# MLP stage, groups 1 to 15: normalised rows turned on VectorE and by on-chip transfers instead of on TensorE

**Profiler page.** One profiled execution on the slowest core, in us unless ns is written; L12 is line 12 of the kernel. 1 busy time (PEld: TensorE's weight loads), 2 busy tenths in 40 slices (PEclk: granted clock), 3 DMA queues, 4 the chain that ended last, 5 costly groups with the idle time before them and its releaser, 6 DMA issues.

```text
span 1732.2 us, 38236 instructions
## 1 busy us (share of the span) xinstructions
PE 1716.3 (99%) x15355; PEld 1498.5 (87%) x15355; DVE 1128.8 (65%) x2746; ACT 641.7 (37%) x1255; POOL 91.1 (5%) x68
## 2 busy tenths in 40 slices
PE   9999999999999999999999999999999999999999
PEld 7888888888888888888768999999999999999998
DVE  5888888888888888888775444544544444554443
ACT  3554555444544545454452222222212222222221
POOL 3000000000001000000000000000000000000000
PEclk9999999999999999999999999999999999999999
DMA  6111111111111101110411111011111101111100
GB/s 177 40 41 38 40 58 58 39 54 36 43 58 39 58 36 39 58 55 22 147 56 55 55 56 55 22 45 42 54 54 54 42 30 36 54 54 54 55 19 19
DMA packets 66844, 88.92 MB, mean 51 GB/s; under 512 B 12066, under 2 KB 66340, under 8 KB 66788
## 3 DMA queue, kind: packets, MB, share of 16 engines
q1 hardware_dynamic: 64880, 87.63, 15.0%
q0 software_dynamic: 560, 0.29, 0.1%
q10 hardware_dynamic: 1348, 0.21, 0.1%
HBM read 50.37 MB, written 37.75 MB: 51 GB/s over the span
## 4 chain that ended last, share of the span: by engine, by line
PE 98%; DVE 2%; ACT 0%; issue 0%; DVEq 0%; ACTq 0%
PE bank L1418 30%; PE bank L319 23%; PE bank L465 23%; PE bank L1614 3%; PE bank L1513 2%; PE bank L1642 2%; PE bank L1587 2%; PE bank L1470 1%; PE bank L1625 1%; PE bank L1445 1%; PE bank L307 1%; PE bank L1526 1%; PE bank L1575 1%; PE bank L1650 1%; PE bank L1556 1%; PE bank L1564 1%
## 5 line engine op out<-in xcount | busy, mean ns | idle before, releaser
L465 PE MATMUL bank<-w2s,hid 128*128 128x384 f32 x2304 | 437.1, 338 | 1.2 <-DVE hid L334 1.2
L465 PEld LDWEIGHTS bank<-w2s,hid 128*128 128x128 f32 x2304 | 404.4, 188 | 14.9 <-DVE hid L334 2.0
L395 ACT ACTIVATE kT<-bank,hb 128x512 f32<-128x512 f32 x192 | 132.3, 689 | 629.1 <-PE bank L319 622.6
L332 DVE CAST hid<-kT 128x512 fp32r<-128x512 f32 x192 | 82.1, 427 | 412.7 <-ACT kT L395 411.9
L319 PE MATMUL bank<-nht,w1s 128*128 128x512 f32 x864 | 216.8, 395 | 0.6 <-DVE nht L298 0.6
L319 PEld LDWEIGHTS bank<-nht,w1s 128*128 128x128 f32 x864 | 160.4, 188 | 31.5 <-DVE nht L298 1.0
L319 PE MATMUL bank<-wk,w1s 128*128 128x512 f32 x576 | 149.5, 394 | 0.0
L334 DVE TENSOR_TENSOR hid<-kT,hid 128x512 fp32r<-128x512 f32 x192 | 133.0, 693 | 6.6
L319 PEld LDWEIGHTS bank<-wk,w1s 128*128 128x128 f32 x576 | 106.6, 187 | 17.5
L1418 PE MATMUL bank<-w3t,xt 128*128 128x384 f32 x576 | 119.2, 352 | 0.0
L1418 PEld LDWEIGHTS bank<-w3t,xt 128*128 128x128 f32 x576 | 99.2, 188 | 13.1 <-issue 7.6
(11 more groups left out here) (289 smaller groups left out, 2318.4 us busy)
## 6 DMA issues: line engine op xcount, KB each, us to landing
x_in<-in_x SPq DMA_DIRECT2D x16, 768.0 KB, 4.6
x_scratch<-x SPq DMA_DIRECT2D x16, 768.0 KB, 3.6
x<-x_scratch SPq DMA_DIRECT2D x16, 768.0 KB, 6.1
h_scratch<-y_sb SPq DMA_DIRECT2D x15, 768.0 KB, 3.6
hid<-h_scratch SPq DMA_DIRECT2D x15, 768.0 KB, 4.5
out<-y_sb SPq DMA_DIRECT2D x15, 768.0 KB, 3.6
w_raw<-in_L_ffn_W SPq DMA_DIRECT2D x3, 768.0 KB, 7.7
w_raw<-in_L_ffn_W SPq DMA_DIRECT2D x4, 576.0 KB, 10.6
```

What stands on the lines that cost most here:

```text
L332: nc.vector.tensor_copy(HID[0][:, m % R3, :], hid_f[:, m % R3, :]).then_inc(mlp["h_hi"], 1)
L395: nc.scalar.activation(hid_f[:, m % R3, :], bank[4 + m % 2][:, :], ACT.Gelu, bias=hb[:, m:m + 1]).then_inc(mlp["gelu_done"], 1)
L465: mm = nc.tensor.matmul(bank[t][:, 0:D], HID[a][:, k % R3, ts], W2S[b][:, k, :], start=(k == 0 and i == 0), stop=(k == FC - 1 and i == 2))
```

**Timings so far.**

| what | value |
|---|---|
| median of three runs | 1734.65 us |
| the profiled execution: its own time | 1734.45 us |
| the profiled execution: its span, first to last instruction | 1732.2 us |
| TensorE busy, share of the span | 99% |
| VectorE busy | 65% |
| ScalarE busy | 37% |
| granted TensorE clock, mean | 0.999 |

**Task.**

```python
h = hidden_states + merged
n2 = _ln(h, g2, b2)                   # (h - mean) * rsqrt(var + 1e-5) * g2 + b2, rows of 384
ffn = gelu(n2 @ W1 + bf1, approximate=False) @ W2 + bf2      # 384 -> 1536 -> 384
return h + ffn
```

**Modification.** For groups 1 to 15 TensorE's transposes are gone. Instead:

1. SyncE loads the next group's `h` a second time, in another order of rows, straight into `n2` (`load_by_block`): four transfers of 32 partitions. Partition 32a+i holds in its four slots t the rows 128a+32t+i. The plain load of `h` stays, for the residual.
2. VectorE takes the statistics from that copy, in step 3 instead of 5, and scales it in place, in step 4 instead of 7.
3. Behind the scaling, still in step 4, VectorE turns 32x32 blocks (`flip_blocks`): four instructions of 128 x 384 from `n2` to `flipped` (the memory of `U`, free in this stage).
4. SyncE moves the blocks to the partitions where they belong (`move`): 16 transfers inside SBUF, 32 partitions x 3 x 128 elements each (48 KB, in runs of 512 bytes), to `turned_rows` (the memory of `WV`, `WQ` and `WO`, which for that are now one tensor).
5. ScalarE's `turned_high` in steps 8 to 10 waits for all 16 and reads `turned_rows` in SBUF instead of a bank.

```diff
--- before.py
+++ after.py
@@ -81,6 +81,7 @@
     adj_g = tiles(adj.rearrange("b n d -> (b n) d"))
     out_g = tiles(out.rearrange("b n d -> (b n) d"))
     x1_g, h_g = tiles(x1_d), tiles(h_d)
+    h_blocks = h_d.rearrange("(g a t i) d -> g i a t d", a=T, t=T, i=P // T)
     chunks = lambda w: w.rearrange("(c p) n -> p c n", p=P)
     column = lambda v: v.rearrange("(c p) -> p c", p=P)
     row = lambda v: v.rearrange("(a n) -> a n", a=1)
@@ -104,9 +105,8 @@
         iota = cst[:, o:o + K]
         WMR = [sb(f"wmr{i}", [P, C, WM], F32R) for i in range(2)]
         WK = [sb(f"wk{i}", [P, C, D], F32R) for i in range(2)]
-        WV = sb("wv", [P, C, D])
-        WQ = sb("wq", [P, C, D])
-        WO = sb("wo", [P, C, D])
+        WVQO = sb("wvqo", [P, 3, C, D])
+        WV, WQ, WO = (WVQO[:, i, :, :] for i in range(3))
 
         names = ("gb1", "gb2", "gb3", "g1", "b1", "bq", "bk", "bv", "wr", "cT", "bqT", "bkT", "bvT")
         cols = sb("cols", [P, len(names), C])
@@ -214,12 +214,17 @@
         h_in, x1_in, n2, NT2, res, o_sb = hid, x1, v_sb, NHT, nh, y_sb[:, :, 0:D]
         hid_f = kT[:, :].rearrange("p (r n) -> p r n", r=R3)
         y_f = q_blk[:, :, :].rearrange("p b s -> p (b s)")[:, 0:C * GT].rearrange("p (c n) -> p c n", c=C)
+        SQ = 32
+        EB = D // SQ
+        flipped = U[:, :, :, :, :].rearrange("p c h b k -> p (c h b k)")[:, 0:T * D].rearrange("p (e n) -> p e n", e=EB)
+        turned_rows = WVQO[:, :, :, :].rearrange("p w c n -> p (w c n)")[:, 0:C * GT].rearrange("p (c n) -> p c n", c=C)
+        MOVES, BY_TILE = 16 * T * T, 16 * T
         mlp_stats, mlp_mv, mlp_var, mlp_rstd = stats, mv, small[:, X_VAR, :], small[:, X_RSTD, :]
 
         h_stored, h_ready = sem("h_stored"), sem("h_ready")
 
         mlp = {n: sem("mlp_" + n) for n in ("h_loaded x1_loaded stat_step var_ready rstd_ready n2_ready res_step res_ready n2t_mm n2t_taken n2t_hi "
-                                   "n2t_lo h_mm gelu_done h_hi h_lo out_mm out_tile out_taken stored "
+                                   "hp_loaded n2x n2x_moved n2t_lo h_mm gelu_done h_hi h_lo out_mm out_tile out_taken stored "
                                    "small_loaded w1_loaded0 w1_loaded1 w1_loaded2 w1_hi w1_lo "
                                    "w2_loaded0 w2_loaded1 w2_loaded2 w2_loaded3 w2_hi w2_lo").split()}
         mlp_small = [(hb[:, :], column(bf1)), (g2c[:, :], column(g2)), (b2c[:, :], column(b2)),
@@ -230,11 +235,17 @@
         def rows_in(g):
             return res if isinstance(g, int) and g == 0 else h_in
 
+        def stat_rows(g):
+            return res if isinstance(g, int) and g == 0 else n2
+
         def normalise(dve, g):
 
-            dve.wait_ge(mlp["h_loaded"], g * 16 + 16)
+            if isinstance(g, int) and g == 0:
+                dve.wait_ge(mlp["h_loaded"], 16)
+            else:
+                dve.wait_ge(mlp["hp_loaded"], g * BY_TILE)
             for t in range(T):
-                ins = nc.vector.bn_stats(mlp_stats[:, t, :], rows_in(g)[:, t, :])
+                ins = nc.vector.bn_stats(mlp_stats[:, t, :], stat_rows(g)[:, t, :])
             ins.then_inc(mlp["stat_step"], 1)
             dve.wait_ge(mlp["stat_step"], g * 2 + 1)
             nc.vector.tensor_copy(order[:, :], mlp_stats[:, 0, 0:1])
@@ -247,12 +258,20 @@
         def scale_rows(dve, g):
 
 
-            dve.wait_ge(mlp["n2t_mm"], g * C)
             dve.wait_ge(mlp["rstd_ready"], g + 1)
             for t in range(T):
-                ins = nc.vector.tensor_scalar(n2[:, t, :], rows_in(g)[:, t, :], mlp_mv[:, t, 0:1], mlp_rstd[:, t:t + 1],
+                ins = nc.vector.tensor_scalar(n2[:, t, :], stat_rows(g)[:, t, :], mlp_mv[:, t, 0:1], mlp_rstd[:, t:t + 1],
                                               ALU.subtract, ALU.mult)
             ins.then_inc(mlp["n2_ready"], 1)
+
+        def flip_blocks(dve, g):
+
+            dve.wait_ge(mlp["n2_ready"], g + 1)
+            if not (isinstance(g, int) and g == 1):
+                dve.wait_ge(mlp["n2x_moved"], (g - 1) * MOVES)
+            for t in range(T):
+                ins = nc.vector.transpose(flipped[:, :, t * SQ:(t + 1) * SQ], n2[:, t, :].rearrange("p (e i) -> p e i", e=EB))
+            ins.then_inc(mlp["n2x"], 1)
 
         def power(pool, g):
 
@@ -287,8 +306,13 @@
 
             if not (isinstance(g, int) and g == 0):
                 act.wait_ge(mlp["n2t_lo"], g * C - C + c + 1)
-            act.wait_ge(mlp["n2t_mm"], g * C + c + 1)
-            nc.scalar.activation(affine(g)[:, c, :], bank[TB[c]][:, :], ACT.Identity, bias=b2c[:, c:c + 1],
+            if isinstance(g, int) and g == 0:
+                act.wait_ge(mlp["n2t_mm"], c + 1)
+                rows_t = bank[TB[c]][:, :]
+            else:
+                act.wait_ge(mlp["n2x_moved"], g * MOVES)
+                rows_t = turned_rows[:, c, :]
+            nc.scalar.activation(affine(g)[:, c, :], rows_t, ACT.Identity, bias=b2c[:, c:c + 1],
                                  scale=g2c[:, c:c + 1]).then_inc(mlp["n2t_taken"], 1)
             act.wait_ge(mlp["n2t_taken"], g * C + c + 1)
             nc.scalar.copy(NT2B[odd][0][c], affine(g)[:, c, :]).then_inc(mlp["n2t_hi"], 1)
@@ -302,7 +326,7 @@
             if c == 0:
                 pe.wait_ge(mlp["n2_ready"], g + 1)
             if c == 2:
-                pe.wait_ge(mlp["n2t_taken"], g * C + 1)
+                pe.wait_ge(mlp["n2t_taken"], 1)
             for t in range(T):
                 mm = nc.tensor.transpose(bank[TB[c]][:, t * P:(t + 1) * P], n2[:, t, c * P:(c + 1) * P], ident)
             mm.then_inc(mlp["n2t_mm"], 1)
@@ -360,11 +384,33 @@
                 sp.dma_start(h_in[:, :, :], h_g[g]).then_inc(mlp["h_loaded"], 16)
                 sp.dma_start(x1_in[:, :, :], x1_g[g]).then_inc(mlp["x1_loaded"], 16)
 
+            def load_by_block(g):
+
+                if isinstance(g, int) and g == 1:
+                    sp.wait_ge(mlp["n2t_mm"], C)
+                else:
+                    sp.wait_ge(mlp["n2_ready"], g)
+                    sp.wait_ge(mlp["n2x"], g - 1)
+                for a in range(T):
+                    sp.dma_start(n2[a * SQ:(a + 1) * SQ, :, :], h_blocks[g][:, a, :, :]).then_inc(mlp["hp_loaded"], 16)
+
+            def move(g):
+
+                sp.wait_ge(mlp["n2t_taken"], g * C)
+                sp.wait_ge(mlp["n2x"], g)
+                for a in range(T):
+                    for r in range(T):
+                        sp.dma_start(turned_rows[r * SQ:(r + 1) * SQ, :, a * P:(a + 1) * P],
+                                     flipped[a * SQ:(a + 1) * SQ, r::T, :]).then_inc(mlp["n2x_moved"], 16)
+
             def group(g, odd, first, last, second=False):
+                if not last:
+                    load_by_block(g + 1)
                 if not first:
                     store(g - 1)
                 if not last:
                     load(g + 1)
+                    move(g + 1)
 
             def store(g):
                 sp.wait_ge(mlp["out_taken"], g * T + T)
@@ -439,10 +485,11 @@
                         residual(g)
                     if m == 2:
                         residual_bias(g)
-                    if m == 5 and not last:
+                    if m == 3 and not last:
                         normalise(dve, g + 1)
-                    if m == 7 and not last:
+                    if m == 4 and not last:
                         scale_rows(dve, g + 1)
+                        flip_blocks(dve, g + 1)
                     if not last and TURN_AT <= m < TURN_AT + C:
                         turned_low(dve, g + 1, 1 - odd, m - TURN_AT)
 
@@ -473,8 +520,6 @@
                 for m in range(1, FC):
                     if not first or m >= UP_AHEAD:
                         up(pe, g, odd, m, first)
-                    if not last and TURN_AT <= m < TURN_AT + C:
-                        turn(pe, g + 1, m - TURN_AT)
                     down(g, m - 1, first)
                 if not last:
                     up(pe, g + 1, 1 - odd, 0, False)
```

**Forecast.** TensorE, 99% busy at full clock, was taken as the bound. Span 1732.2 - 19.5 (turns) + 1.6 (group 0) = 1714.3 us; with 2.25 around it and 0.2 for the median, 1716.7 us was forecast, range 1714.5 to 1725.

**After the run.** The edit saved 1.1% of the run time.

The changed kernel took 1716.08 us (median of 4 runs, 1714.46 to 1717.26) against 1734.72 us before: a ratio of 0.9894, 95% interval 0.9877 to 0.9911. The forecast was 1716.7 us. The profiled execution has a span of 1714.0 us, forecast 1714.3.

A forecast was written before the change was run, and what follows sets the result against it.

The forecast's parts named there:

- TensorE is the bound and a turn costs what it takes on its list: MLP, from 925 us: fifteen groups lose three turns, 0.43 us each, 1.30 us a group, 19.5 us in all.
- The flips go at one pass: VectorE, step 4: four block transposes at the statistics row's 546 ns, 1.93 us, 2.0 with the semaphore wait.
- Half pace: Rival, VectorE step 4: block transposes take 0.85 us each, 3.4 us for four; 1721.6 us, chance 0.16.
- a price per block: Rival, VectorE step 4: 12 blocks at a fixed price, up to 7.4 us for four; 1781 us, chance 0.08.
- VectorE has 3.2 us of room: Step 4, groups 1 to 14: four transposes may take 3.2 us; each us above costs TensorE one per group.
- The moves are covered: SyncE's 16 moves: 7.4 us of issues plus 2.0 to land, hidden by four steps' distance; price nothing.
- the limit, 16.3 us: Latest end of the moves after the flips, at 1304.7, before down(9) on TensorE waits.
- the sign I had named: Profile after, ScalarE: the first read of `turned_rows` shows no wait on a transfer.
- The rival by which moves run one after the other: SyncE moves: 2.0 us each, 32 us, ending 15.7 us over the limit; about 1950 us, chance 0.03.
- Group 0 gives 1.6 us back: Group 0, thin cover: TensorE loses 1.5 us by down(5), 1.6 with the semaphore, once.
- the first loss: Group 0, split of step 4: done at 925.9 where its reader stood at 925.54, 0.35 us lost.
- the fourth rival: Turns partly free through an unseen wait, such as a 3 us late landing in group 0; 1720 us, chance 0.10.

The follow-up runs named there:

- flips twice: Changed kernel with each group's four block transposes done twice, the first time into spare memory: 1725.17 us, 0.9945 of the kernel before.
- 24 moves: Changed kernel with 8 more moves per group to spare memory ahead of the 16, all awaited by ScalarE: 1734.78 us, 1.0003 of the kernel before.

**Why the prediction was right.**

- *TensorE is the bound and a turn costs what it takes on its list.* Shown: the kernel without turns gains 19.47 us, the one with dead turns loses 19.2 to 19.5. The price read from the distance of starts, 0.43 us a turn, came out: the interval of a group fell by 1.30 us; the matmul rows' own length (272 ns, overlapping) would not have given it.
- *The flips go at one pass, 1.93 us for four.* 1.96 measured. Half pace and a price per block, the first two rivals, are out. The row of the flips has a mean of 546 ns, as that of the statistics. By the rule of the Trainium skill quoted in the forecast ("Vector Engine (DVE) Microarchitecture Reference", the reshape front-end), one element per cycle and lane, with the estimate of 557 ns worked out from it, the trace agrees; no run here has a flip of another width, so the fixed part and the part per element aren't told apart.
- *VectorE has 3.2 us of room.* 3.3 to 3.4 (flips twice). Right within 0.2 us.
- *The moves are covered.* Right, but with two terms mis-sized that lay on the same side. The issue, taken as 0.46 us from four 192 KB stores, is 0.64: the moves end after 11.7 us and not 9.4. And the limit, 16.3 us, is 15.6 to 15.8: down(9) at 1309.02 has all three turns ahead of it, and I took off two, 0.9 us instead of 1.3. (The sum as I wrote it also gives 1304.9 and not 1304.7; and from ScalarE's read to the weight loads it takes 3.3 to 3.4 us, where my pieces add up to 3.26.) The cover shrank from 6.9 us to 4.0 and held. In group 0, where I worked out no limit for the moves, it was thinner: landed after 12.4 us, limit 14.3. There the sign I had named, a first read of the turned rows without a wait, did not come: that read waited 1.95 us. That it reached nobody I had not forecast for this group; the 1.9 us that were left there are luck. The rival by which moves run one after the other, at 2 us each, is out: 16 issues in 10.26 us, each landed 2.0 us later. The rule of the Trainium skill beside it ("DMA: Bandwidth & Descriptors", bandwidth and rules for kernel authors), that small transfers pay mostly overhead, is true of each move here, since its 48 KB take the 2.0 us to landing that a store of 192 KB takes; but the overheads overlap.
- *Group 0 gives 1.6 us back.* 1.5 to 1.8 measured, in the two places named (0.76 and 1.02 us of waiting loads). The shares were off: the wait for the load by block was 0.64 us where I had 0.2, so the first loss was 0.74 and not 0.35, and the second added 0.9 and not 1.15. That the two errors cancelled is luck.
- *A late landing makes the gain smaller.* That wait of 0.64 us is all there was of it, a real part of group 0's loss; the fourth rival is out at the size I gave it, 3 us.

**What to carry to other kernels.**

Work can leave a saturated TensorE at its full price in the distance of starts if each replacement ends before its reader; count, for each new piece, the latest end that its reader allows, and not only the time it takes. A wait on an engine that isn't the bound is worth nothing up to that limit and everything beyond it, so the measured prices of the pieces (here the issue of a small move) matter most where the cover is thin. The first round of a pipeline has other neighbours than the steady ones (here a limit of 14.3 us instead of 15.7) and is worth a sum of its own. When the stage ahead jitters by more than the effect, measure from a fixed event.

**What the runs showed of the hardware.**

- A block transpose of 128x384 float32 takes 536 ns in the middle, 546 on the mean (534 to 579); with the target in 3 x 4 pieces of 32 columns the mean is 546 ns too.
- SyncE takes 0.60 us and a gap of 0.04 for an issue of 48 KB from 32 to 32 partitions within SBUF (0.68 to 0.70 in group 0), with 512-byte or 1536-byte runs alike, against 0.44 to 0.49 for 192 KB between SBUF and HBM; GpSimd took 0.55 for its eight. In the middle each lands 2.0 us later (2.1 for GpSimd's, 2.4 at most), with 16, 20 or 32 in a row.
- ScalarE's read of 512 columns takes 808 ns from SBUF and 774 ns from a bank.
- After a wait of 6.5 us TensorE's granted clock is at the 1.2 GHz level for most of the next down (0.55 on the mean of 4 us) and its twelve loads take 1.5 us more than after a short wait. After the waits of 2.9 and 3.1 us in group 0 of "flips twice" and of "24 moves" it is 0.68 and 0.62, and the loads of the next down and up take 1.6 and 1.5 us more. After waits of 1.1 us it stays at 1.00, and twelve loads take 2.06 us. The longer stalls are paid twice.
